# A vision-transformer layer on eight cores: values projected as rows and spread by copies in SBUF, experts on 42, 127 and 127 tokens, eight warming products

## The chip, the cores and the metric

The kernel runs on the 8 cores of one Trainium2 chip, each with an eighth of the 64 images and no traffic between cores. The time is in device microseconds (us) of the slowest core. PE is TensorE, ACT ScalarE, DVE VectorE, POOL GpSimd; SP is the engine that only issues DMAs here. Each engine works through its own list of instructions in order, and semaphores join the lists.

## The reference, cut to what matters

Sixteen-pixel patches of 64 images are normalised, projected to 256 features and normalised again; a class token and positions are added, which gives 37 tokens for each image. Then come two layers:

```python
h = ln(h + attn(h, Wq..Wo, bq..bo))          # 16 heads of 16, softmax over 37 keys
h = ln(h + attn2(h, W_qkv) + moe(h))         # attn2: no output projection
# moe: gate = softmax(h @ W_gate + b_gate); the two largest of 8 experts;
#      sum over them of gate_e * (h @ W_experts[e] + b_experts[e])
```

All is float32. The expert layer is computed densely, for all eight experts, and weighted with a row of eight weights that is zero but for two.

## The kernel before, in words

A core has 8 images, 296 tokens. Everything that is done by rows of tokens runs over three tiles of 2, 3 and 3 images (74, 111, 111 rows, `ROWS`); attention runs over pairs of images, `u` = 0 to 3 for the first layer and 4 to 7 for the second. Each engine's order is written out by hand, step by step with its tile or unit (`scores(5)`, `divide(2)`), and the order is what most of the change rewrites.

For a unit, PE makes the `scores` of two images side by side: the two images stand in the 64-column halves of the array (`AT` = 64), two groups of heads in its row halves. DVE's `less_max` subtracts the row maximum, ACT's `exps` exponentiates, PE's `turn_probs` turns the probabilities so that three heads with 37 keys each stand in 111 partitions (six blocks of heads, `BLOCKS`), ACT copies them out as `pT`, and PE's `outputs` multiplies them with `vbd`, a block-diagonal arrangement of the values, which carries a column of ones for the softmax sum. DVE's `divide` divides by it.

The values come to `vbd` by a way of four steps. `values_in(b)` on PE projects them transposed, features in partitions (batches of 2 and of 6 images); `values(b)` on ACT copies them out with their bias, three copies side by side; `turn_values(u)` on PE turns them back, four transposes for each pair; `block_values(u)` on DVE multiplies them with a mask into the blocks of `vbd`.

The expert products are made in three terms each of high and low parts in FP32R, tokens against weights of two experts at a time (512 columns): six matrix instructions for each tile and pair of experts. The low parts of tokens and of weights are subtractions on POOL (`tokens_rest`, `experts_rest`). DVE or ACT with POOL weigh the results and add them up: a tile's sum goes through the steps of `STEPS`, which DVE takes one after another (`add_offsets`, `add_experts`, `add_attended`, `add_side`). `add_attended` adds the second attention, which SP brings to rows with `put_rows`: for each pair four copies within SBUF, of 32 and 5 rows. `add_side` adds what POOL has summed from ACT's scaled products (`add_scaled`, line 385). `finish` and `last_normed` make the last norm, `store` writes a tile.

A float32 product stands in the profile as two matrix instructions, an FP32R product as one.

Of the kernel before, what the change touches and what calls it, by code (L numbers as in the profile page):

```python
# [46 lines left out]
BATCHES = ((0, 1), (1, 3))  # L47
# [6 lines left out]
VW = HD + 1  # L54
PAIRS = B // 2
# [6 lines left out]
PROBS = HEADS * S  # L62
TILE_PAIRS = ((0,), (1, 2), (2, 3))
CUT = 32
# [11 lines left out]
def vit_layer(nc, a):  # L76
    with ExitStack() as ctx:
# [14 lines left out]
        late = sb("late", [PAD, D + E])  # L92
        bo_row, bg_row = late[0:FULL, 0:D], late[0:FULL, D:D + E]
        be = sb("be", [E, D])
# [10 lines left out]
        vmask = cst[0:FULL, C_VM:C_VM + HEADS]  # L105
# [20 lines left out]
        v3 = sb("v3", [P, DC, B, FULL])  # L126
        vbd = sb("vbd", [FULL, B, HEADS * VW])
        prob = sb("prob", [LIVE, 2, PROBS + S])
        pT = sb("pT", [FULL, 2, len(BLOCKS) * PW])
# [3 lines left out]
        arow = sb("arow", [FULL, TILES, D])  # L133
# [8 lines left out]
        tok = sb("tok", [FULL, TILES, D])  # L142
# [7 lines left out]
        lg = sb("lg", [FULL, TILES, E])  # L150
        lmax = sb("lmax", [FULL, TILES])
        lsub = sb("lsub", [FULL, TILES, E])
        ge = sb("ge", [FULL, TILES, E])
        gsum = sb("gsum", [FULL, TILES])
        grec = sb("grec", [FULL, TILES])
        gate = sb("gate", [FULL, TILES, E])
        top = sb("top", [FULL, TILES, E])
        topi = sb("topi", [FULL, TILES, E], U32)
        topf = sb("topf", [FULL, TILES, TOP])
        iota = sb("iota", [FULL, E])  # L160
        chosen = sb("chosen", [FULL, TILES, TOP, E])
        comb = sb("comb", [FULL, TILES, E])
        combT = sb("combT", [E, TILES, FULL])
        acc = sb("acc", [FULL, TILES, D])
        scaled = sb("scaled", [FULL, 2, 2, D])
        side = sb("side", [FULL, TILES, D])
        y = sb("y", [PAD, TILES, D])
        stat4 = sb("stat4", [FULL, TILES, 6])
        mv4 = sb("mv4", [FULL, TILES, 2])
        rstd4 = sb("rstd4", [FULL, TILES])  # L170
        minus_half = sb("minus_half", [FULL, 1])
        var_eps = sb("var_eps", [FULL, 4, TILES])
# [5 lines left out]
        scaled_made, side_made, perm_made = map(sem, ("scaled_made", "side_made", "perm_made"))  # L178
        in_att = [sem(f"in_att{t}") for t in range(TILES)]
        acc_made = [sem(f"acc_made{t}") for t in range(TILES)]  # L180
# [32 lines left out]

        def score_banks():
# [12 lines left out]
        def batch_of(b):  # L227
            t0, t1 = BATCHES[b % len(BATCHES)]
            return t0, t1, ROW0[t0], ROW0[t1], IMAGE0[t0], IMAGE0[t1]

        def batch_with(u):
            return len(BATCHES) * (u // PAIRS) + (0 if u % PAIRS == 0 else 1)

        def units_of(b):
            return (1, PAIRS)[b % len(BATCHES)]

# [3 lines left out]
        def _(sp):  # L240
# [22 lines left out]

            def put_rows(p):

                sp.wait_ge(o_made, PAIRS + p + 1)
                for i in range(2):
                    image = 2 * p + i
                    t = max(k for k in range(TILES) if IMAGE0[k] <= image)
                    r0 = S * (image - IMAGE0[t])  # L270
                    for k0, k1 in ((0, CUT), (CUT, S)):
                        sp.dma_start(arow[r0 + k0:r0 + k1, t, :], osb[AT * i + k0:AT * i + k1, p, :]).then_inc(in_att[t], 16)

            def store(t):
                sp.wait_ge(yn_made, t + 1)
                sp.dma_start(a["out"][t, 0:LOADED[t], :], y[0:LOADED[t], t, :]).then_inc(in_out, 16)

            put_rows(0)
# [1057 lines left out]
```

## Time and profile before

| | |
|---|---|
| median of 3 runs | 94.63 us (94.51 to 94.70) |
| the profiled execution's own time | 94.49 us |
| its span, first to last instruction of the slowest core | 92.9 us |
| spans of the eight cores | 91.3 to 92.9 us |
| granted TensorE clock, mean of a core | 0.975 to 0.991 |
| PE / DVE / ACT / POOL busy, share of the span | 85% / 64% / 41% / 41% |

All times below are counted from the start of the span of the slowest core. 1.6 us of the execution's time lie outside the span. An engine's busy time says how much it had to do, not whether it set the end: for that one reads the chain of waits, which is followed back from the last instruction, and the idle time that stands before an instruction.

### The profile page before, as it was taken

To read this page: it belongs to the slowest core of one execution; us is meant where nothing else is said; L and a number is where in the kernel's file an instruction comes from. 1 tells how busy PE (TensorE), PEld (TensorE's weight loads), DVE (VectorE), ACT (ScalarE), POOL (GpSimd) and SP (SyncE) were. 2 spreads that over 40 slices of the span, in tenths; PEclk is the share of its full clock that TensorE was granted. 3 is DMA by queue.
4 is the path that set the end of the run, shared out by engine and by line. 5 is a ranking of instruction groups with operands and counts; after the bars stand their busy time and mean duration, and the time that the engine had idled before them with its cause. 6 is when DMAs were issued, how large, how long until landed. Compare 5 with 4: busy or idle time off the path is not lost.

```text
span 92.9 us, 2415 instructions; the slowest of 8 cores (91.3 to 92.9 us)
## 1 busy us (share of the span) xinstructions
PE 79.1 (85%) x706; PEld 61.9 (67%) x706; DVE 59.9 (64%) x163; ACT 37.8 (41%) x97; POOL 37.7 (41%) x82
## 2 busy tenths in 40 slices
PE   3992899899899987999999899999979999998000
PEld 2881687567899866869776579985747777676000
DVE  4352439367666569795677855599898684766740
ACT  3311225012679976855531567534352615051000
POOL 2082043435273799419306441620470048047030
PEclk9999999999999999999999999999999999999985
DMA  1489999998400000000000000000001012002001
GB/s 16 136 182 255 237 230 332 425 395 300 180 4 0 4 7 0 0 0 7 0 0 7 4 0 0 0 0 7 0 0 30 20 31 56 6 14 71 0 0 49
DMA packets 2718, 6.98 MB, mean 75 GB/s; under 512 B 417, under 2 KB 1522, under 8 KB 2578
## 3 DMA queue, kind: packets, MB, share of 16 engines
q1 hardware_dynamic: 2706, 6.84, 25.4%
q8 instruction: 6, 0.10, 0.5%
q14 instruction: 6, 0.05, 0.2%
HBM read 6.22 MB, written 0.31 MB: 70 GB/s over the span
## 4 chain that ended last, share of the span: by engine, by line
PE 45%; DVE 18%; issue 13%; POOL 9%; DMA 7%; ACT 1%; DVEq 1%; SPq 1%; POOLq 1%; ACTq 0%
PE ps L716 12%; DMA wp<-in_wp 7%; POOL side L385 5%; PE ps L649 5%; PE ps L763 4%; PE ps L777 4%; PE ps L658 4%; PE ps L737 3%; POOL rstd L325 2%; PE ps L686 2%; PE ps L751 2%; DVE vbd L1035 2%; PE ps L788 2%; DVE kz L1024 2%; PE ps L679 2%
## 5 line engine op out<-in xcount | busy, mean ns | idle before, releaser
L352 POOL TENSOR_TENSOR we_lo<-we,we_hi 128x512 fp32r<-128x512 f32 x8 | 10.0, 1277 | 4.5 <-ACT we_hi L494 4.5
L322 POOL TENSOR_SCALAR var_eps<-mv 111x1 f32<-111x1 f32 (+1 forms) x6 | 1.1, 191 | 17.5 <-DVE mv L1157 12.8
L716 PE MATMUL ps<-tT,wb 128*128 128x74 f32 (+1 forms) x48 | 8.0, 316 | 0.2
L716 PE MATMUL ps<-hT,wa 128*128 128x74 f32 (+1 forms) x48 | 7.8, 315 | 0.1
L716 PEld LDWEIGHTS ps<-hT,wa 128*128 128x128 f32 x48 | 7.3, 191 | 0.7 <-issue 0.7
L716 PEld LDWEIGHTS ps<-tT,wb 128*128 128x128 f32 x48 | 7.2, 191 | 0.7 <-issue 0.7
L520 ACT ACTIVATE scaled<-ps,comb 111x256 f32<-111x256 f32 (+1 forms) x12 | 5.0, 465 | 6.2 <-PE ps L824 6.2
L824 PE MATMUL ps<-we_hi,tT_hi 128*111 128x512 f32 (+1 forms) x22 | 7.5, 421 | 0.0
L463 ACT ACTIVATE prob<-prob 101x592 f32<-101x592 f32 x8 | 5.5, 693 | 4.0 <-DVE prob L1047 4.0
L824 PE MATMUL ps<-we_hi,tT_lo 128*111 128x512 f32 (+1 forms) x22 | 6.9, 394 | 0.0
L824 PE MATMUL ps<-we_lo,tT_hi 128*111 128x512 f32 (+1 forms) x22 | 6.9, 393 | 0.0
L1045 DVE TENSOR_REDUCE mx<-ps 101x16 f32<-101x592 f32 x8 | 6.2, 772 | 1.0 <-PE ps L751 1.0
L1035 DVE TENSOR_TENSOR vbd<-ps,cst 111x512 f32<-111x512 f32 x8 | 5.5, 683 | 2.1 <-PE ps L737 2.1
L1047 DVE TENSOR_TENSOR prob<-ps,mx 101x592 f32<-101x592 f32 x8 | 6.2, 776 | 0.8
L952 DVE BATCH_NORM_STATS2 stat<-xt 111x6 f32<-111x384 f32 (+1 forms) x6 | 3.1, 550 | 5.7 <-DMA xt<-in_xt 5.7
L530 ACT ACTIVATE xT<-ps,cst 128x111 f32<-128x111 f32 (+1 forms) x9 | 2.4, 342 | 10.0 <-PE ps L632 10.0
L763 PE MATMUL ps<-perm,prob 101*111 101x101 f32 x48 | 6.3, 267 | 0.0
L649 PE MATMUL ps<-wp,xT 128*111 128x256 f32 (+1 forms) x18 | 4.6, 390 | 2.0 <-DMA wp<-in_wp 1.8
L777 PEld LDWEIGHTS ps<-vbd,pT 111*37 111x37 f32 (+1 forms) x192 | 4.8, 114 | 2.2 <-issue 1.8
L469 ACT ACTIVATE pT<-ps 111x444 f32<-111x444 f32 x8 | 4.3, 542 | 4.5 <-PE ps L763 4.4
L751 PE MATMUL ps<-kz,qT 64*64 64x148 f32 (+1 forms) x128 | 5.8, 295 | 0.4 <-DVE kz L1024 0.3
L777 PE MATMUL ps<-vbd,pT 111*37 111x51 f32 (+1 forms) x192 | 5.6, 207 | 0.5 <-DVE osb L1058 0.5
(119 smaller groups left out, 169.9 us busy)
## 6 DMA issues: line engine op xcount, KB each, us to landing
we<-in_we SPq DMA_DIRECT2D x1, 2048.0 KB, 15.8
wp<-in_wp SPq DMA_DIRECT2D x2, 384.0 KB, 7.6
wa<-in_wa SPq DMA_DIRECT2D x1, 768.0 KB, 11.8
wb<-in_wb SPq DMA_DIRECT2D x1, 768.0 KB, 17.3
xt<-in_xt SPq DMA_DIRECT2D x2, 336.0 KB, 8.7
rows<-in_rows SPq DMA_DIRECT2D x1, 336.0 KB, 10.8
wa<-in_wa SPq DMA_DIRECT2D x1, 256.0 KB, 11.1
arow<-osb SPq DMA_DIRECT2D x8, 32.0 KB
```

Of the source, the lines that this page charges most:

```text
L352: pool.tensor_tensor(we_lo[:, i, cut], we[:, i, cut], we_hi[:, i, cut].bitcast(F32), ALU.subtract).then_inc(welo_made, 1)
L463: act.activation(p8, p8, ACT.Exp, scale=float(HD) ** -0.5).then_inc(exp_made, 1)
L520: act.activation(scaled[0:m, q, k, :], bank(EXPERT[pair % 2])[0:m, k * D:(k + 1) * D], ACT.Copy, scale=comb[0:m, t, e:e + 1]).then_inc(sca ...
L649: pe.matmul(bank(EMBED[t])[0:m, 0:D], xT[t][:, f, 0:m], wp[:, f, :], start=(f == 0), stop=False)
L716: last = pe.matmul(bank(to)[:, c * (n1 - n0):(c + 1) * (n1 - n0)], w[:, i, j * D + c * P:j * D + (c + 1) * P], src[:, i, n0:n1], start=(i ...
L751: last = pe.matmul(bank(SCORES + r)[AT * i:AT * i + m, c * KW:(c + 1) * KW], qT[GROUP * r:GROUP * (r + 1), c, n0:n0 + m], kz[GROUP * r:GRO ...
L763: last = pe.transpose(bank(PT)[0:FULL, b * PW:b * PW + LIVE], prob[:, u % 2, h0 * S:h0 * S + FULL], perm[:, :])
L777: last = pe.matmul(bank(O)[AT * i:AT * i + m, h0 * VW:(h0 + w) * VW], pT[0:w * S, u % 2, n0:n0 + m], vbd[0:w * S, 2 * p + i, h0 * VW:(h0 + ...
L824: last = pe.matmul(bank(b)[0:m, :], x[:, i, n0:n0 + m], w[:, i, 2 * pair * D:2 * (pair + 1) * D], start=(k == 0), stop=(k == len(terms) - 1))
L1035: dve.tensor_tensor(vbd[:, 2 * p:2 * p + 2, :].rearrange("p i (h v) -> p i h v", v=VW)[:, :, :, 0:HD], bank((QX, KX)[p % 2])[0:FULL, 0:2 * ...
L1045: dve.tensor_reduce(m16, score_banks(), AX.X, ALU.max).then_inc(max_made, 1)
L1047: dve.tensor_tensor(prob[:, u % 2, 0:PROBS].rearrange("p (g j k) -> p g j k", g=RG, k=S), score_banks(), m16.unsqueeze(3).to_broadcast([LI ...
```

## The change

Values: `value_rows_in(n, k)` projects the values of layer n with the tokens as the stationary operand, so that they come out as rows of tokens (2, 3 and 3 images, 256 columns); `value_rows(n, k)` on ACT copies them to `vrow`, 17 columns to a head with the ones already there; SP's `spread_values(n, image)` puts them into the blocks of `vbd` with three copies within SBUF for an image, 42 rows of 408 or 340 bytes each. The heads are reordered in the weights so that each copy is contiguous, keys stand 42 apart instead of 37 (five rows of another image meet probabilities that are zero), and `vbd` is cleared once at the start, as are `prob`, `vrow` and `combT` set. The value bias moves into `turned_outputs` (first layer; two activations for one) and into a ninth row of the expert offsets (second layer). `values_in`, `values`, `turn_values`, `block_values` are gone.

Experts: the token tiles of the expert part become 42, 127 and 127 (`MROWS`). The first is computed in plain float32, the two experts of a pair in the two 64-column halves; it has no high and low parts. Since tiles no longer match, SP's `move_tokens(t)` copies the normed tokens of tiles 1 and 2 to `tm` (three copies each) and `put_rows` cuts at the new borders.

Warming products: `keep_warm(4)` to `keep_warm(11)`, products of zeros with 256 columns, that wait for the last reader of their bank.

All orders are written anew. SP's list after the loads:

```
spread_values(0, 0..7), move_tokens(1), spread_values(1, 0..7), move_tokens(2),
put_rows(0), put_rows(1), put_rows(2), store(0), put_rows(3), store(1), store(2)
```

PE's list from the first transposed tokens on:

```
turn_tokens(0) shift(1) shift(2) keys_in(0) queries_in(0) value_rows_in(0,0) turn_tokens(1)
scores(0) turn_tokens(2) value_rows_in(0,1) keys_in(1) queries_in(1) keep_warm(4)
turn_probs(0) scores(1) outputs(0) value_rows_in(0,2) scores(2) turn_outputs(0) turn_probs(1)
project(0) outputs(1) scores(3) turn_probs(2) keep_warm(5) turn_outputs(1) outputs(2)
keep_warm(6) turn_normed(0) turn_probs(3) gates(0) turn_outputs(2) value_rows_in(1,0)
project(1) experts(0,0) outputs(3) keys_in(2) turn_outputs(3) queries_in(2) turn_normed(1)
project(2) gates(1) turn_weights(0) scores(4) value_rows_in(1,1) keep_warm(7) turn_normed(2)
offsets(0) value_rows_in(1,2) keys_in(3) queries_in(3) turn_probs(4) gates(2) turn_weights(1)
scores(5) experts(0,1) experts(0,2) outputs(4) scores(6) turn_probs(5) experts(0,3) outputs(5)
scores(7) turn_probs(6) experts(1,0) experts(1,1) outputs(6) offsets(1) turn_probs(7)
experts(1,2) outputs(7) turn_weights(2) experts(1,3) experts(2,0) offsets(2) experts(2,1)
experts(2,2) keep_warm(8) keep_warm(9) keep_warm(10) last_expert(0) last_expert(1) keep_warm(11)
```

The core of the diff:

```diff
+SPLIT = (0, 42, 169, B * S)
+MROWS = tuple(b - a for a, b in zip(SPLIT, SPLIT[1:]))
+KP = 42
+VROWS = 3 * KP
-PROBS = HEADS * S
+PROBS = HEADS * KP
+VTILES = (((0, 2), (2, 5), (5, B)), ((0, 2), (2, 5), (5, B)))
...
+            def spread_values(n, image):
+                k = max(j for j, (i0, i1) in enumerate(VTILES[n]) if i0 <= image)
+                r0 = S * (image - VTILES[n][k][0])
+                sp.wait_ge(row_v_sb, sum(len(x) for x in VTILES[:n]) + k + 1)
+                if n > 0:
+                    sp.wait_ge(o_ps, image // 2 + 1)
...
+                for j in range(KB):
+                    c0, c1 = SLOT0[j] * VW, (SLOT0[j] + len(SPREAD[j])) * VW
+                    sp.dma_start(vbd[KP * j:KP * (j + 1), image, c0:c1], vrow[r0:r0 + KP, n, k, c0:c1]).then_inc(in_v[PAIRS * n + image // 2], 16)
...
+            def move_tokens(t):
+                for k, n0, n1 in moved(t):
+                    sp.wait_ge(tok_made, k + 1)
+                    for a, b in sixteens(n1 - n0):
+                        r, q = n0 + a - ROW0[k], n0 + a - SPLIT[t]
+                        sp.dma_start(tm[q:q + b - a, t, :], tok[r:r + b - a, k, :]).then_inc(in_tm[t], 16)
...
-            pool.memset(prob[:, :, PROBS:], 0.0).then_inc(zeros_made, 1)
+            pool.memset(prob[:, :, :], 0.0).then_inc(zeros_made, 1)
+            pool.memset(combT[:, :, :], 1.0).then_inc(row_one, 1)
+            pool.memset(vrow[:, :, :, :], 1.0).then_inc(rows_set, 1)
+            pool.memset(vbd[:, :, :], 0.0).then_inc(blank_made, 1)
...
-            def values(b):
...
+            def value_rows(n, k):
+                i0, i1 = VTILES[n][k]
+                m, count = S * (i1 - i0), sum(len(x) for x in VTILES[:n]) + k
+                act.wait_ge(row_v_ps, count + 1)
...
+                act.activation(vrow[0:m, n, k, :].rearrange("p (h v) -> p h v", v=VW)[:, :, 0:HD],
+                               bank(VX)[0:m, 0:D].rearrange("p (h v) -> p h v", v=HD), ACT.Copy).then_inc(row_v_sb, 1)
...
             def keep_warm(k):
+                if TURN in held:
+                    pe.wait_ge(*held[TURN])
                 pe.matmul(bank(TURN)[:, 0:IDLE], idle[:, 0:P], idle[:, :], start=True, stop=True)
...
-            def turn_values(u):
...
+            def value_rows_in(n, k):
...
+                take(VX, row_v_sb, count + 1)
+                for i in range(DC):
+                    last = pe.matmul(bank(VX)[0:m, 0:D], src[:, i, S * i0:S * i1], w[:, i, 2 * D:3 * D], start=(i == 0), stop=(i == DC - 1))
...
             def outputs(u):
...
+                    pe.wait_ge(in_v[u], 16 * 2 * KB)
...
             def experts(t, pair):
...
+                if t == 0:
+                    pe.wait_ge(tT_sb, 1)
+                    pe.wait_ge(in_we, 16)
+                    for i in range(DC):
+                        for q in range(2):
+                            last = pe.matmul(bank(b)[AT * q:AT * q + m, 0:D], tT[:, i, n0:n0 + m], we[:, i, (2 * pair + q) * D:(2 * pair + q + 1) * D],
+                                             start=(i == 0), stop=(i == DC - 1))
+                    last.then_inc(ex_ps, 1)
+                    return
...
-            def block_values(u):
```

## Rows read from the trace of the kernel before

**Rows 1.** Busy time by stretches: stretch, length, each engine (instructions), granted clock, DMA.

```profile
21.80:60.20 38.40, 36.63 (x376) 31.07 (x377) 26.73 (x72) 23.55 (x59) 19.78 (x31) 1.00 0.07 24
60.20:88.30 28.10, 24.85 (x251) 17.98 (x249) 21.45 (x53) 8.93 (x22) 9.52 (x18) 1.00 0.08 20
88.30:92.90 4.60, 0.00 (x0) 0.00 (x0) 1.02 (x3) 0.00 (x0) 0.75 (x2) 0.68 0.09 25
```

**Rows 2.** The chain of waits, its end: start, duration, what.

```profile
85.06 0.75 POOL side L385
...
87.16 0.49 DVE acc L1148
```

**Rows 3.** The chain of waits, PE's products in it, without overlaps.

```profile
26.12 4.70 PE ps L716 x24
...
36.42 0.93 PE ps L788 x4
...
37.79 0.63 PE ps L777 x24
...
46.41 1.04 PE ps L716 x8
...
54.53 1.74 PE ps L716 x8
56.27 0.58 PE ps L763 x6
56.84 0.45 PE ps L737 x4
...
70.55 1.40 PE ps L824 x6
```

**Rows 4.** Timeline of PE: start, duration, line, operation, idle time before it.

```profile
16.75 1.05 PE L679 MATMUL ps<-gc,srow 3*74 3x256 f32 x4 [0.34 <-ACT gc L536]
...
21.83 1.98 PE L716 MATMUL ps<-hT,wa 128*128 128x74 f32 x16
...
41.02 0.71 PE L777 MATMUL ps<-vbd,pT 111*37 111x51 f32 x24
...
45.71 0.70 PE L777 MATMUL ps<-vbd,pT 111*37 111x51 f32 x24
```

**Rows 5.** Line 1035 (`block_values`) alone, by stretch: DVE busy (instructions).

```profile
60.20:88.30 28.10, 2.04 (x3) 1.00 0.08 20
```

**Rows 6.** Timeline of DVE.

```profile
49.67 0.41 DVE L1075 TENSOR_SCALAR tok<-z,mv,rstd 111x256 f32<-111x256 f32 x1
...
55.25 1.06 DVE L1148 SCALAR_TENSOR_TENSOR acc<-ps,comb,acc 74x256 f32<-74x256 f32 x2 [0.24 <-DVE acc L1119]
...
77.22 0.41 DVE L1124 TENSOR_TENSOR acc<-arow,acc 111x256 f32<-111x256 f32 x1
```

**Rows 7.** The issues of `put_rows` on SP: ns min/median/max of all 16.

```profile
L272 SPq DMA_DIRECT2D arow<-osb x16: 529/656/816, 68.9 to 83.7; - x16
```

**Rows 8.** Timeline of SP, the first copy of `put_rows`, then the first two together.

```profile
68.92 0.61 SPq L272 DMA_DIRECT2D arow<-osb  x1
68.92 1.47 SPq L272 DMA_DIRECT2D arow<-osb  x2
```

**Rows 9.** Timeline of SP, the longest issue.

```profile
4.12 1.27 SPq L256 DMA_DIRECT2D rows<-in_rows  x1
```

**Rows 10.** DMA engines busy, 68.9 to 71.3 us in 40 slices of 0.06 us (tenths).

```profile
DMA  0000000000000000000005663000000000010000
```

**Rows 11.** ACT's copy of 256 columns out of PSUM, shapes apart: count, busy, mean ns, idle before.

```profile
L520 ACT ACTIVATE scaled<-ps,comb 111x256 f32<-111x256 f32 x8 | 3.3, 469 | 6.2 <-PE ps L824 6.2
```

**Rows 12.** Timeline of POOL at the start.

```profile
1.06 0.16 POOL L290 MEMSET prob<- 101x74 f32 x1 [0.36 <-POOLq L1329]
1.15 0.10 POOL L291 MEMSET minus_half<- 111x1 f32 x1
...
6.21 0.19 POOL L331 TENSOR_SCALAR var_eps<-mv 74x1 f32<-74x1 f32 x1
```

More of the change, by code:

```diff
@@ L867, in _ @@
             queries_in(0)
+            value_rows_in(0, 0)
             turn_tokens(1)
-            values_in(0)
+            scores(0)
             turn_tokens(2)
-            scores(0)
+            value_rows_in(0, 1)
             keys_in(1)
             queries_in(1)
-            values_in(1)
-            turn_values(0)
+            keep_warm(4)
+            turn_probs(0)
             scores(1)
-            turn_probs(0)
-            turn_values(1)
             outputs(0)
+            value_rows_in(0, 2)
             scores(2)
@@ L883, in _ @@
             project(0)
-            turn_values(2)
             outputs(1)
+            scores(3)
             turn_probs(2)
-            turn_values(3)
+            keep_warm(5)
             turn_outputs(1)
-            scores(3)
+            outputs(2)
+            keep_warm(6)
             turn_normed(0)
-            outputs(2)
+            turn_probs(3)
+            gates(0)
+            turn_outputs(2)
+            value_rows_in(1, 0)
+            project(1)
+            experts(0, 0)
+            outputs(3)
@@ L892, in _ @@
             keys_in(2)
+            turn_outputs(3)
             queries_in(2)
-            turn_outputs(2)
-            gates(0)
-            turn_probs(3)
-            project(1)
-            outputs(3)
-            values_in(2)
-            turn_outputs(3)
-            scores(4)
-            project(2)
-            experts(0, 0)
-            turn_normed(1)
-            experts(0, 1)
-            turn_weights(0)
-            gates(1)
+            turn_normed(1)
+            project(2)
+            gates(1)
@@ L908, in _ @@
+            turn_weights(0)
+            scores(4)
+            value_rows_in(1, 1)
+            keep_warm(7)
             turn_normed(2)
             offsets(0)
-            values_in(3)
-            turn_probs(4)
-            turn_values(4)
+            value_rows_in(1, 2)
             keys_in(3)
             queries_in(3)
-            turn_values(5)
+            turn_probs(4)
             gates(2)
+            turn_weights(1)
+            scores(5)
+            experts(0, 1)
+            experts(0, 2)
@@ L1128, in add_side @@
                 dve.wait_ge(side_made, 3 * (t + 1))
-                dve.tensor_tensor(dst, side[0:ROWS[t], t, :], src, ALU.add).then_inc(acc_made[t], 1)
+                dve.tensor_tensor(dst, side[0:MROWS[t], t, :], src, ALU.add).then_inc(acc_made[t], 1)
             def add_experts(t, pair):
-                m, step = ROWS[t], f"e{pair}"
+                m, step = MROWS[t], f"e{pair}"
                 src, dst = step_of(t, step)
```

500 lines of the change are left out of this document (261 added, 239 removed).

## The prediction

> **What bounds the kernel now.** I read the windows first [rows 1]. From 21.8 to 60.2 us, from the first keys to the last queries, PE is busy 36.63 of 38.40 us at a granted clock of 1.00, and no other engine passes 27: PE's list sets the pace of this stretch. From 60.2 to 88.3 DVE and PE share it: PE 24.85, DVE 21.45 of 28.10. The chain of waits tells which one ends last [rows 2]: POOL's last addition of scaled experts ends at 85.81, DVE adds it, and DVE's two products with the last experts start at 87.16; PE has by then nothing left to do. From there to the end of the span, 5.7 us, comes a tail of norm and store that the change leaves alone. Before 21.8 the loads and the projection set the pace. So the sum has two terms: what PE's list loses up to the last queries, and what DVE's list loses behind them.
>
> **Prices on PE** [rows 3]. The chain counts a stretch of products without overlap. Key, query and value products of two images take 1.04 us, of six images 4.70/3 = 1.57 in the first layer and 1.74 in the second. Turning a pair of values takes 0.45, turning probabilities 0.58, an expert pair in high and low parts 1.40. Plain float32 with 256 columns: `project`, two products, 0.93. That is the price of one `value_rows_in`, and half of it, 0.465, that of one warming product.
>
> The experts in column halves are not in the trace. Done one after the other, the four products would cost 2 × 0.93 = 1.86; fully side by side 0.93. The nearest row is `outputs`: 24 instructions of 51 columns in column halves take 0.63 us, and at the rate of `project` (0.93/4 for 256 columns) they would take 1.11. The factor is 0.57, so I take 1.06.
>
> **Term one, 21.8 to 60.2.** Removed from PE: four `values_in`, 1.04 + 1.57 + 1.04 + 1.74 = 5.39; five of the eight `turn_values`, 2.25; `experts(0,0)` and `experts(0,1)`, 2.80; `turn_probs(4)`, moved behind the last queries, 0.58: 11.02 in all. Added: six `value_rows_in`, 5.58; the new `experts(0,0)`, 1.06; four warming products, 1.86: 8.50. Net -2.52. I charge the warming products in full; they stand where PE waits for DVE, and the 1.77 us of idle time in this stretch could hide nearly all of them, so this end is -4.4. If the column halves don't overlap it is -1.7. Ahead of the stretch, PE waits 0.34 us at `shift(0)` for ACT's copy of the projected rows [rows 4]; that copy moves ahead of two others on ACT, and PE has other work there, so -0.34. Term one is -2.86.
>
> **Term two, behind the last queries.** DVE loses three `block_values`, 2.04 [rows 5], and gets `add_experts(0,1)`, which stood ahead of this stretch, 1.06 [rows 6]: -0.98. PE must not be later: it loses 3 × 0.45 and 2 × (1.40 - 1.06), and gets 0.58 + 1.06 + 3 × 0.465, which is +1.0. Starting at 60.2 - 2.86 = 57.3 with 24.85 + 1.0 of work and waits in the share of term one's stretch (1.77/36.63, so 1.2), it ends at 84.4, and its next-to-last product group, the first that DVE needs, half of 1.40 before, at 83.7. DVE wants it at 87.16 - 3.84 = 83.3. So PE is level with DVE, give or take 0.4 that I leave to the range, and a faster DVE alone would bring nothing more.
>
> **What is costed at nothing, and its cover.** ACT loses the threefold copies of values and gets six copies of 256 columns, 0.47 each [rows 11], and four more activations in `turned_outputs`; it is idle for 14.9 of 38.4 us [rows 1]. If that cover were gone, the six would cost 2.8. POOL gets memsets of 1428 + 384 + 1632 + 2176 = 5620 elements a partition. Two rows give 0.16 us for 74 elements and 0.10 for one [rows 12], 0.8 ns an element beyond the start: 4.6 us, from 1.06 to about 5.8, while `deviation(0)` starts at 6.21 today, behind copies that move later. At the price of POOL's addition of 256 elements, 0.75 us or 2.9 ns each [rows 2], they would end at 17.5 and hold the statistics, and PE behind them, some 7 us. A memset reads nothing, so I take the first. DVE in stretch one loses five `block_values`; it was not the bound there.
>
> **The copies on SP** are the new long path. In the trace SP issues 16 copies within SBUF, 0.53 to 0.82 us each [rows 7]; the first, of 32 rows, takes 0.61, and the first two, of 32 and 5 rows, 1.47 together [rows 8], so the 5 rows are the dear ones. I take the row of 32 for the 42 rows, 0.61 and 0.03 between two: 0.64 a copy; ends 0.53 and 0.85, and far off the 1.27 of one load [rows 9]. The first copy's packets are done at 70.4 [rows 10], 0.9 behind its issue.
>
> First layer: today's first keys and queries end 1.98 behind 21.83 [rows 4]; less 0.34, plus 0.93 and ACT's 0.47, SP can start at 24.9. `outputs(2)`, at 41.02 now, comes to 40.0 by PE's list (two `values_in` and four `turn_values` out, three rows of values and two warming products in); its 18 copies may take 0.79 each. `outputs(3)`, 45.71 now, comes to 45.2; its 24 copies may take 0.81. At 0.64 both are covered.
>
> Second layer: SP first waits for the normed tokens of tile 1. They are made at 50.08 [rows 6], less 2.86 is 47.2, and two copies of `move_tokens(1)` make it 48.5. Behind stand 24 value copies, three of `move_tokens(2)` and then `put_rows`, whose tenth copy `add_attended(1)` needs; that DVE step stands at 77.22 [rows 6] and wants to be at 73.4. The thirteen others at 0.68 with their gaps take 8.8, the last lands 0.9 later: 15.2 us are left for the 24, 0.63 each. At 0.64 they are 0.2 late, which I round away. Here is the thin cover: behind `add_attended(1)` DVE's whole rest is queued, and every 0.1 us in the price of a copy costs 2.4 us.
>
> The Trainium skill (DMA: Bandwidth & Descriptors, Anatomy of one DMA) speaks against many small copies: it puts the fixed cost of a DMA near 2.0 us, where this trace has 1.5 from issue to the last packet [rows 8, 10], which doesn't show the semaphore's own arrival. By the page every copy would land 0.5 later, `add_attended(1)` 0.7 late, and the time would be 91.4.
>
> **The sum.** -2.86 - 0.98 = -3.84. The profiled execution took 94.49, inside 0.02 of the lowest of the three shown and 0.14 under their median; 94.49 - 3.84 = 90.65, so I say 90.7.
>
> **The rivals.** First, SP's queue holds the second layer, on the other side: the place is `put_rows` behind 24 value copies, the price 24 × (p - 0.63). At p = 0.79 it has eaten the gain, at 0.85, where the 5-row copies lie, it costs 5.3 and the time is 95.9, at 1.27 it is 106. For it: 42, like 5, is no multiple of 16, and no row has 42. Against: 14 of the 16 issues are not at the top, and 42 rows are nearer to 32.
>
> Second, a better case: the warming products fall into waits (-1.86), and the stalls of DVE behind 60.2 shrink with PE's earlier `outputs`. Of the 6.65 us in which DVE is not busy there [rows 1], a fifth gives -1.3: 87.5. Against: POOL's additions of scaled experts stay as they are.
>
> Third, the change shortens PE's list, but the end doesn't move: POOL's chain for the last tile, fed by ACT from PE, ends last [rows 2] and gives the gain back. It would need POOL 3.8 us later against PE than today: 94.5. Against: POOL is busy only 9.5 of 28.1 us there.
>
> Fourth, the clock. It is 1.00 while PE is busy and 0.68 in the last stretch, where PE has nothing to do [rows 1]. With 2 us less work in front of the same waits, and waits for copies added, it could fall to its lower level, 1.2 of 2.4 GHz, where products take twice as long: 5 us of work at that level add 5 us, 95.7. The Trainium skill (TensorE: Matmul & The Clock Gate, HAM oscillation) describes that: waits for data between bursts of products bring the lower clock back each time. I hold it unlikely, as no gap on PE as planned is longer than those that left it at 1.00.
>
> **How the numbers follow.** As summed, 89.3 to 91.9: 0.44. Better, 86.8 to 89.3: 0.14. Copies late, p between 0.68 and 0.78: 91.9 to 94.3, 0.19. Copies late beyond that, 94.3 to 100: 0.11. Gain given back, 94 to 95: 0.07, in equal parts faster, same and slower. Clock or memsets, 95 and more: 0.05. What differs by less than 0.2% can't be told from no change. Faster 0.44 + 0.14 + 0.19 + 0.02 = 0.79; same 0.04 with a little of the copies' case; slower 0.17. The range 87.6 to 94.4 leaves out half of the better case and the last two: some 0.2. The forecast's own range is 89.3 to 91.9.
>
> **What would show it.** Right: the last queries end near 57.3; `value_rows_in` at 0.93 and the new expert pair near 1.06; SP's value copies at 0.64 apart; `outputs` never waiting for a copy; DVE's last expert products at 83.3; the clock 1.00 to PE's end. Wrong: `add_attended(1)` or `outputs` released by a DMA; copies at 0.8; PE idle ahead of the warming products by more than they take; `deviation(0)` behind 7 us.

## The result, and the profile after

The changed kernel takes 104.63 us (median of 4 runs, 102.62 to 106.73) against 94.62 (94.51 to 94.70): 1.092 times as long, interval 1.079 to 1.105. The forecast was 90.7, in a range of 87.6 to 94.4. Some executions of any of these kernels, before too, take some per cent more with a few cores at a lower granted clock; ratios leave them out, and where a chip left too few others only medians are given.

The profiled execution took 105.19 us. Its cores end between 98.0 and 103.7 us; before, the slowest ended at 92.9. The page is of core 1, the slowest. Its clock by slices of 2.6 us in tenths, its DMA packets (2718 before), and the chain of waits by engine and by line:

```profile
PEclk9999999995799999955699999999999999556997
...
DMA packets 5775, 8.00 MB, mean 77 GB/s; under 512 B 3202, under 2 KB 4578, under 8 KB 5634
...
SPq 41%; PE 29%; DVE 9%; issue 9%; DMA 4%; POOL 3%; ACT 1%; POOLq 1%; DVEq 1%; ACTq 0%
SPq L319 32%; PE ps L917 5%; SPq L329 5%; PE ps L937 4%; PE ps L820 3%; SPq L337 3%; PE ps L722 3%; PE ps L733 3%; PE ps L800 2%; DMA arow<-osb 2%; DVE acc L1234 2%; DMA vbd<-vrow 2%; PE ps L872 1%; PE ps L742 1%; PE ps L714 1%
```

Two things stand out. SP's queue, hardly in the chain before, is 41% of it, and L319, the value copies, 32% alone. And the clock has three dents while PE still has work, where before it read 1.00 from 21.8 to 88.3 us [rows 1].

To see the first without the second, take core 2 of the same execution, whose granted clock stays at 1.00 up to 80 us. The timeline of SP there:

```profile
25.17 20.71 SPq L319 DMA_DIRECT2D vbd<-vrow  x24
45.98 5.63 SPq L337 DMA_DIRECT2D tm<-tok  x3
51.76 21.25 SPq L319 DMA_DIRECT2D vbd<-vrow  x24
73.12 2.08 SPq L337 DMA_DIRECT2D tm<-tok  x3
75.30 8.24 SPq L329 DMA_DIRECT2D arow<-osb  x12
```

The issues of the value copies and of `put_rows`, ns min/median/max, same core:

```profile
L319 SPq DMA_DIRECT2D vbd<-vrow x48: 757/761/1541, 25.2 to 72.3; - x48
...
L329 SPq DMA_DIRECT2D arow<-osb x16: 513/642/752, 75.3 to 86.7; - x16
```

A copy is issued in 0.76 us, and the queue gets through one in 0.87 in the first layer ((45.98 - 25.17)/24) and 0.89 in the second. The second layer's copies also start late, at 51.76 where the forecast had 48.5: the normed tokens of tile 1, which SP waits for, are made at 50.10, no earlier than before (50.08). `put_rows` costs what it did [rows 7] but starts at 75.30, and before at 68.92 [rows 8]. What waits for it, and PE around it, core 2; first the timeline of PE:

```profile
20.00 0.31 PE L752 MATMUL ps<-cst,pack 111*99 111x111 f32 x1 [0.73 <-POOL pack L418]
...
38.00 0.70 PE L861 MATMUL ps<-vbd,pT 126*37 126x51 f32 x24 [0.82 <-DMA vbd<-vrow]
41.67 0.70 PE L861 MATMUL ps<-vbd,pT 126*37 126x51 f32 x24 [1.01 <-DMA vbd<-vrow]
...
57.74 3.16 PE L800 MATMUL ps<-tT,wb 128*128 128x222 f32 x16
...
85.35 1.19 PE L917 MATMUL ps<-we_hi,tT_hi 128*127 128x512 f32 x2 [4.64 <-DVE y L1234]
86.34 1.05 PE L917 MATMUL ps<-we_lo,tT_hi 128*127 128x512 f32 x2
...
88.79 0.62 PE L917 MATMUL ps<-we_lo,tT_hi 128*127 128x512 f32 x2
```

And the timeline of DVE:

```profile
82.86 0.43 DVE L1210 TENSOR_TENSOR acc<-arow,acc 127x256 f32<-127x256 f32 x1 [2.11 <-DMA arow<-osb]
...
84.72 0.48 DVE L1234 SCALAR_TENSOR_TENSOR y<-ps,comb,acc 127x256 f32<-127x256 f32 x1
...
92.50 0.48 DVE L1234 SCALAR_TENSOR_TENSOR acc<-ps,comb,acc 127x256 f32<-127x256 f32 x1 [0.24 <-DVE acc L1210]
```

Read it as a chain. `add_attended(1)` waits for rows of `put_rows` and stands at 82.86, before at 77.22 [rows 6]. `add_experts(1,3)` is queued behind it on DVE (84.72). It reads the bank that `experts(2,1)` must have, so PE stops for 4.64 us, and when it starts again its pairs of products take 1.05 us in place of 0.62: the lower of the two clock levels, 1.2 of 2.4 GHz. The last experts reach DVE at 92.50, before at 87.16 [rows 2].

The two terms, on core 2: PE's first keys start at 21.63 (21.83 before [rows 4]) and its last queries end at 60.90 (57.74 and 3.16); before they ended at 60.29 (57.12 and 3.17 in its timeline). So term one is +0.61 in place of -2.86. From there to DVE's last experts it is 31.60 us against 26.87: term two is +4.7 in place of -0.98. Core 1, with its dents, ends 5.7 us after core 2.

### The profile page after: what moved, and what is told of

It is laid out like the page before. It is cut to its first block, busy times and chain, and to the rows that moved or that the text cites. A ratio compares the mean times of both kernels' runs of the same rounds, so it can differ in the third digit from the quotient of the medians.

```text
span 103.7 us, 2443 instructions; the slowest of 8 cores (98.0 to 103.7 us)
## 1 busy us (share of the span) xinstructions
PE 85.0 (82%) x690; PEld 64.0 (62%) x690; DVE 56.4 (54%) x155; ACT 36.8 (35%) x98; POOL 41.6 (40%) x76
## 4 chain that ended last, share of the span: by engine, by line
SPq 41%; PE 29%; DVE 9%; issue 9%; DMA 4%; POOL 3%; ACT 1%; POOLq 1%; DVEq 1%; ACTq 0%
SPq L319 32%; PE ps L917 5%; SPq L329 5%; PE ps L937 4%; PE ps L820 3%; SPq L337 3%; PE ps L722 3%; PE ps L733 3%; PE ps L800 2%; DMA arow<-osb 2%; DVE acc L1234 2%; DMA vbd<-vrow 2%; PE ps L872 1%; PE ps L742 1%; PE ps L714 1%
## 5 line engine op out<-in xcount | busy, mean ns | idle before, releaser
L917 PE MATMUL ps<-we_hi,tT_hi 128*127 128x512 f32 x14 | 5.6, 488 | 5.3 <-DVE y L1234 5.3
L601 ACT ACTIVATE scaled<-ps,comb 127x256 f32<-127x256 f32 (+1 forms) x12 | 5.2, 468 | 12.3 <-PE ps L917 11.6
L861 PEld LDWEIGHTS ps<-vbd,pT 126*37 126x37 f32 (+1 forms) x192 | 5.2, 116 | 5.1 <-issue 4.7
L861 PE MATMUL ps<-vbd,pT 126*37 126x51 f32 (+1 forms) x192 | 5.7, 209 | 2.9 <-DMA vbd<-vrow 2.6
L722 PE MATMUL ps<-idle 128*128 128x256 f32 x24 | 7.9, 445 | 0.0
L1119 DVE TENSOR_SCALAR kz<-kT,cst 128x148 f32<-128x148 f32 (+1 forms) x16 | 4.9, 371 | 4.4 <-ACT kT L525 4.4
L408 POOL TENSOR_TENSOR rstd<-var_eps,minus_half 111x1 f32<-111x1 f32 (+3 forms) x9 | 5.9, 654 | 1.3
L846 PE MATMUL ps<-perm,prob 101*126 101x101 f32 x48 | 6.2, 271 | 0.2
L846 PEld LDWEIGHTS ps<-perm,prob 101*126 101x126 f32 x48 | 4.9, 151 | 1.6 <-issue 1.5
L722 PEld LDWEIGHTS ps<-idle 128*128 128x128 f32 x24 | 5.2, 234 | 0.9
```

The lines of the kernel that those rows point to most:

```text
L408: pool.tensor_tensor(out[0:m, t:t + 1], var_eps[0:m, norm, t:t + 1], minus_half[0:m, :], ALU.pow).then_inc(signal, 1)
L722: pe.matmul(bank(TURN)[:, 0:IDLE], idle[:, 0:P], idle[:, :], start=True, stop=True)
L846: last = pe.transpose(bank(PT)[0:VROWS, b * PW:b * PW + LIVE], prob[:, u % 2, h0 * KP:h0 * KP + VROWS], perm[:, :])
L861: last = pe.matmul(bank(O)[AT * i:AT * i + m, h0 * VW:(h0 + w) * VW], pT[0:w * KP, u % 2, n0:n0 + m], spread_heads(2 * p + i, b, w), start ...
L917: last = pe.matmul(bank(b)[0:m, :], x[:, i, n0:n0 + m], w[:, i, 2 * pair * D:2 * (pair + 1) * D], start=(k == 0), stop=(k == len(terms) - 1))
```

## The experiments

**One copy by itself.** The kernel before, with three copies within SBUF of each of ten shapes added on SP where nothing follows them:

```
+sp.dma_start(probe[0:42, ...], h[0:42, 0, 0:102])   # and 32, 5, 48, 28, 14, 64 rows, 42 rows of 1024 bytes
```

> The kernel before with thirty idle copies within SBUF issued by SP between the first tokens and put_rows, three of each shape, into a tensor that nobody reads. Theory one (the price of a copy is set by how its rows divide among the DMA engines and how many there are): 32 rows at 0.53 to 0.61 us, 42 rows at 0.76, 5 rows at 0.75, 48 and 64 rows like 32 or a little more, 42 rows of 340, 408 and 1024 bytes alike. Rival (the price is set by bytes, or by the start partition): 42 rows of 1024 bytes dearer than of 408, or the copy from partition 37 to 42 dearer than the one from 0 to 0. The time stays that of before within 0.5 us under both, as SP is idle there.

The issues, ns min/median/max, of 32, 42, 42 (1024 bytes a row), 5, 48, 28, 14 and 64 rows, and of 42 rows from partition 37 to partition 42:

```profile
L282 SPq DMA_DIRECT2D probe<-h x3: 591/592/613, 24.5 to 25.8; - x3
L284 SPq DMA_DIRECT2D probe<-h x3: 747/765/869, 26.4 to 28.1; - x3
L288 SPq DMA_DIRECT2D probe<-h x3: 745/746/746, 31.3 to 32.9; - x3
L290 SPq DMA_DIRECT2D probe<-h x3: 668/669/697, 33.7 to 35.1; - x3
L292 SPq DMA_DIRECT2D probe<-h x3: 538/586/592, 35.8 to 37.0; - x3
L294 SPq DMA_DIRECT2D probe<-h x3: 745/772/813, 37.7 to 39.3; - x3
L296 SPq DMA_DIRECT2D probe<-h x3: 746/746/746, 40.1 to 41.7; - x3
L298 SPq DMA_DIRECT2D probe<-h x3: 592/593/1320, 42.5 to 44.5; - x3
L300 SPq DMA_DIRECT2D probe<-h x3: 747/797/807, 45.1 to 46.8; - x3
```

32, 48 and 64 rows cost 0.59; 14, 28 and 42 cost 0.75 to 0.77; 5 rows 0.67. Neither the bytes nor the number of rows sorts these shapes: the cheap ones are those whose rows are a multiple of 16. Another start partition changes little (0.80 against 0.77 for 42 rows, three copies each). The Trainium skill (DMA: Bandwidth & Descriptors, Why a DMA increments its semaphore by 16 and not by 1) has a rule that sorts these rows the same way: a copy from SP runs on the largest number of DMA engines, up to 16, that divides its rows, and the issuing sequencer itself writes the increments of the engines that stay out. By it 42, 28 and 14 rows all run on 14 engines, 5 on 5; that this writing is what takes the 0.16 us no run here shows.

**Shorter copies, all else as changed.**

```
-vbd[KP * j:KP * (j + 1), image, c0:c1], vrow[r0:r0 + KP, n, k, c0:c1]
+vbd[KP * j:KP * j + 32, image, c0:c1], vrow[r0:r0 + 32, n, k, c0:c1]
```

> The changed kernel with 32 rows instead of 42 in each value copy (the last keys of each image are left out of the second factor). Theory one (SP's queue of copies sets the time): issues at about 0.6 to 0.65 instead of 0.76 to 0.86, 24 copies in 15 us instead of 21, PE's waits for the copies in the first layer gone (1.8 us), put_rows 6 to 7 us earlier, 96 to 98 us. Rival (the granted clock and PE's list set it, the copies only go along): issues cheaper, but the time stays above 102.

97.05 us (95.25 to 98.64); before spread from 94.40 to 98.31 on that chip. No product waits for a copy any more. Its core 0, at 1.00 up to 80 us, ends at 91.9, before's at 91.8: on that core the change with cheap copies was still not faster. Five cores show a lower clock from 20 to 30 us, and PE still stops 1.6 us ahead of `experts(2,1)` on core 0.

**`put_rows` on ACT** (the function and its four calls moved from SP's program to ACT's).

> The changed kernel with the sixteen copies of put_rows issued by ACT in place of SP. Theory one: add_attended no longer waits behind 48 value copies, so the last layer's additions come 4 to 6 us earlier, PE's stop of about 5 us ahead of experts(2,1) shrinks, the clock holds, 97 to 100 us; the waits of the first layer (1.8 us) stay. Rival (the clock and PE's list): above 102. ACT has 3.5 of 10 us busy there, so its 16 issues at 0.65 should find room.

101.59 us (98.32 to 102.66). PE's stop ahead of `experts(2,1)` shrinks to 1.07 us on core 4, and its waits for the copies of the first layer stay (1.07 and 1.60): only the second half of the queue's cost goes.

**No warming products** (`keep_warm(4)` to `keep_warm(11)` taken out).

> The changed kernel without the warming products 4 to 11. If they hold the clock: more stretches below 1.00 and the time 1 to 3 us longer. If they only stand in the way (three of them lie on the path ahead of the last expert, 1.1 us): 103 to 104. Theory one (SP sets the time) expects little else: the same times of SP's issues within 1 us.

103.85 us (103.48 to 105.03), on another chip than the 104.63: in the time, neither their cost nor their use can be seen.

**The changed kernel once more**, beside the three that follow.

> The changed kernel itself once more, on the chip of the three kernels beside it. Theory one (SP's queue and the clock that falls in the stops it makes) and every rival: 102 to 106 us.

105.10 us, ratio 1.101 (1.095 to 1.106).

**The old values in the new order** (`values_in`, `turn_values`, `block_values` back, no value copies).

> The changed kernel with the values alone undone: transposed projection, turned back by PE, put in blocks by DVE, 42 keys apart; the experts on 42, 127 and 127 tokens, the warming products (all but two of them) and the new orders stay. Theory one (the copies are the cause of all the loss): SP is idle until move_tokens and put_rows, no wait for a copy, 92 to 95.5 us, no more than 1 us above before. Rival (the experts' tiles and the new order of the last stage cost by themselves, through PE's stop ahead of experts(2,1) and the lower clock behind it): 96 us and above.

110.8 us, 1.174 (1.170 to 1.179), far above the 92 to 95.5 of the theory and on the side of its rival (96 and above). My edit put the eight copies of ones ahead of `deviation(2)` on POOL, so that PE stopped 1.7 us at `turn_stats(2)`; all eight cores then fell to the lower clock within 20 to 40 us. A mishap that says little on the values, and it made the clock the suspect.

**Every third copy issued by ACT**, behind `value_rows` of its tile; then the same with `experts(2,1)` in a bank of the scores and without `keep_warm(8)` to `(10)`.

```
+act.dma_start(vbd[KP * j:KP * (j + 1), image, c0:c1], vrow[r0:r0 + KP, n, k, c0:c1])   # j = 2
```
```
+return SCORES if (t, pair) == (TILES - 1, 1) else EXPERT[pair % 2]
```

> The changed kernel with every third value copy issued by ACT, so that SP issues 16 instead of 24 in a layer: 16 x 0.86 = 13.8 us instead of 20.7. Theory one: as with copies of 32 rows, the first layer's waits gone, put_rows 6 us earlier, 95.5 to 98 us; ACT's 16 issues of 0.76 stand behind its own copies and may cost up to 1 us in the first layer. Rival (PE's list and the clock): above 101.

> The same with experts(2,1) written to a bank of the scores, which is free by then, instead of the bank that DVE's add_experts(1,3) must read first, and without the three warming products ahead of the last experts. Theory two (PE's stop ahead of experts(2,1) and the fall of the clock behind it are the rest of the loss: 1.5 us of stop and 1.5 us of slow products with copies of 32 rows): 2 to 3 us faster than third_on_act, clock 1.00 up to PE's end, 93 to 95. Rival (DVE sets the end anyway): less than 1 us.

102.61 us, 1.077 (1.067 to 1.086), and 101.03, 1.068 (1.063 to 1.073). The waits for copies go, and waits of 1.4 to 3.1 us for ACT's probabilities come instead, on every core; the free bank removes the stop at the end, and the 0.8% that it gives lie within the intervals.

**The start of before in the changed kernel** (DVE's order left, POOL's right), **and a late factor in the kernel before** (POOL).

```
 pixels_rest(2)                 deviation(1)
+pixel_mean(2)                  make_table()
 projected_stats(0)            +deviation(2)
 ...                            inverse_root(1, 0)
 centred(0)                     ones_in()
-pixel_mean(2)                 -deviation(2)
```
```
 make_table()
+pool.memset(spare[:, 0:1800], 0.0)
+pool.memset(spare[:, 1800:3600], 0.0)
 deviation(2)
```

> The changed kernel with the order of before at its start: pixel_mean(2) ahead of projected_stats(0) on DVE, deviation(2) ahead of inverse_root(1, 0) and of ones_in on POOL. Clock theory: the 0.7 us stop ahead of turn_stats(2) is gone, the granted clock of 20 to 30 us is 1.00 on all or nearly all cores (six of eight were at 0.83 or lower), and the time falls by 1 to 3 us, to 101.5 to 103.5 us; the queue of SP still holds the second layer, so no more than that. Rival, that the clock falls there for a reason of its own: no change, 104 to 105.5 us, and most cores at 0.83 again.

> The kernel before with one thing added: two memsets of 1,800 columns each on POOL (about 1.55 us each, worked out from 1.91 us for 2,176 columns in the changed kernel) between the table and deviation(2), so that TensorE finds the factor of turn_stats(2) missing for about 0.7 us, as in the changed kernel; no copy, no expert and no order is changed. Clock theory: in half of the cores or more the granted clock of 20 to 30 us falls to 0.83 or lower, where all eight cores of before show 1.00, and the slowest core ends 2 to 4 us later, 96.5 to 98.5 us. Rival, that a stop costs only its own length: the clock stays at 1.00 and the time is 94.6 to 95.4 us.

The first: 104.27 us (103.11 to 105.06), no gain in time, though only two cores of eight show a lower clock from 20 to 30 us where six, and three when repeated, did. The median of its cores' ends is 98.2 to 98.8 us, in the changed kernel 99.5 to 100.7, but the slowest core falls later, behind the waits for copies. The second: 97.76 us (96.80 to 98.39); three cores fell to 0.66 to 0.72 and end at 95.5 to 96.1, the five others at 93.2 to 94.1. But before itself spread from 94.15 to 103.24 there, and the trace doesn't bear the theory out: at `turn_stats(2)` the three cores that fell waited 0.23, 0 and 0.34 us, and the five that kept 1.00 waited 0.45 to 0.79. One group of products later the three waited 0.49 to 0.60, the five 0.34 to 0.40. So a lower clock in that stretch goes with some 2 us on a core, but which stop brings it, if one does, this run leaves open.

**No stops, with whole and with short copies.** The start of before, the free bank, no `keep_warm(8)` to `(10)`; in the second pair also `last_normed(1)` behind `add_experts(2,2)` on DVE.

```
-last_normed(1)
 add_offsets(2)
 add_experts(2, 2)
+last_normed(1)
```

> As copies_32_rows (the last ten rows of each block of 42 are left out, so that a copy is issued in 0.59 us), with the start in the order of before and with experts(2, 1) written to a bank of the scores, so that it needn't wait for add_experts(1, 3), and without the three warming products ahead of the last experts. If the price on SP and the stops that let the clock fall are all that is wrong with the change, the granted clock is 1.00 from 20 us to the last product on nearly all cores and the time is 90.5 to 92.5 us, what the sum of the prediction gave. Rival, that the chain from the scores to the normalized tokens holds TensorE whatever SP does: 93.5 to 95 us, as before, with TensorE idle for 1 to 2 us in each of the stretches 40 to 50 and 50 to 60 us.

> As copies_32_rows_no_stops (ten of each 42 rows are not copied), with last_normed(1) behind add_experts(2, 2) on DVE, which held add_offsets(2) up for 1.2 us. If DVE's order is what keeps the second term of the sum from showing, the end comes 0.6 to 1.3 us earlier, 92.9 to 93.6 us, and below the kernel before in each undisturbed comparison. Rival (the tail is held by the last products or by POOL): 94.2 us, no change.

> The changed kernel, its copies whole, with the start in the order of before, experts(2, 1) in a bank of the scores, no warming products 8 to 10, and last_normed(1) behind add_experts(2, 2) on DVE. Theory (the price on SP's queue is the larger part): SP still issues 48 copies at 0.86 us, put_rows ends as late as in the changed kernel, add_attended(1) waits, and the time is 99 to 102 us, 5 to 7 us above copies_32_rows_no_stops_2. Rival (the stops and the clock were the larger part, and SP's queue only their cause): 95 to 97 us, within 3 us of the kernel with short copies.

> The changed kernel with experts(2, 1) written to a bank of the scores, so that it doesn't wait for add_experts(1, 3); nothing else. Theory (the stop of 4 to 5 us ahead of experts(2, 1) is mostly the same lateness of put_rows that DVE waits for too): the stop is gone and the last products run early, but DVE's add_attended(1) still waits for its rows, so the end moves by 1 to 3 us, to 101.5 to 103.5 us. Rival (the stop and the half clock behind it are the loss): 5 us or more less, 97 to 99.5 us.

The first took 94.20 us (93.86 to 95.14), its cores 89.9 to 92.8: where its rival had it, above the forecast. The other three ran on one chip beside before (94.34 to 94.91): short copies 92.82, 0.977 (0.972 to 0.983); whole copies 99.54, 1.049 (1.043 to 1.056); the free bank alone 103.04, 1.071 (1.065 to 1.077). So ten rows in each copy cost 6.7 us, with what follows from them, and nothing else differs between the two kernels; the free bank alone is 1.6 below the 104.63 of another chip, whose four runs lie 4.1 apart. SP's queue, core 2, which shows 1.00 from 20 to 80 us in both, with whole and then with short copies:

```profile
25.41 20.31 SPq L323 DMA_DIRECT2D vbd<-vrow  x24
...
51.97 21.40 SPq L323 DMA_DIRECT2D vbd<-vrow  x24
...
75.67 8.24 SPq L333 DMA_DIRECT2D arow<-osb  x12
```

```profile
24.41 16.13 SPq L323 DMA_DIRECT2D vbd<-vrow  x24
...
49.66 17.24 SPq L323 DMA_DIRECT2D vbd<-vrow  x24
...
69.15 8.27 SPq L333 DMA_DIRECT2D arow<-osb  x12
```

`put_rows` starts 6.5 us later with whole copies. Of that, 1.0 stood there before the first copy (25.41 against 24.41), 1.3 came in through the first layer, where `outputs` waits 0.70 and 1.08 us for copies and so the tokens come later, and 4.2 are the 24 copies of the second layer (21.40 against 17.24). `add_attended(1)` and the last experts on DVE, same cores, whole and then short:

```profile
83.32 0.43 DVE L1213 TENSOR_TENSOR acc<-arow,acc 127x256 f32<-127x256 f32 x1 [2.30 <-DMA arow<-osb]
...
90.46 0.48 DVE L1237 SCALAR_TENSOR_TENSOR acc<-ps,comb,acc 127x256 f32<-127x256 f32 x1 [0.24 <-DVE acc L1213]
```

```profile
77.48 0.42 DVE L1213 TENSOR_TENSOR acc<-arow,acc 127x256 f32<-127x256 f32 x1
...
84.64 0.48 DVE L1237 SCALAR_TENSOR_TENSOR acc<-ps,comb,acc 127x256 f32<-127x256 f32 x1 [0.24 <-DVE acc L1213]
```

Both are 5.8 us later, and only with whole copies does DVE wait for `put_rows`. And the clock, same chip, same stretch from 20 to 30 us, core 1 of `free_bank` (start as changed) and of `no_stops` (start of before), timeline of PE:

```profile
19.83 0.31 PE L756 MATMUL ps<-cst,pack 111*99 111x111 f32 x1 [0.73 <-POOL pack L422]
...
21.46 3.05 PE L804 MATMUL ps<-hT,wa 128*128 128x74 f32 x16
24.30 1.91 PE L824 MATMUL ps<-wa,hT 128*74 128x256 f32 x4
```

```profile
20.33 0.26 PE L756 MATMUL ps<-cst,pack 111*99 111x111 f32 x1
...
21.91 2.01 PE L804 MATMUL ps<-hT,wa 128*128 128x74 f32 x16
23.75 1.03 PE L824 MATMUL ps<-wa,hT 128*74 128x256 f32 x4
```

Behind a stop of 0.73 us the same products take half as long again to nearly twice as long. Counted over the profiles of all kernels that keep the new values, the cores that show a granted clock under 0.95 in a stretch of ten microseconds:

| profiles | from 20 to 30 us | from 30 to 80 us |
|---|---|---|
| before | 0 of 8 | 0 of 8 |
| start as changed, a stop of 0.7 us at `turn_stats(2)` (8 kernels) | 37 of 64 | |
| start of before (7 kernels) | 3 of 56 | |
| `outputs` waits for copies (7 kernels) | | 24 of 56 |
| PE waits 1.4 us and more behind ACT's copies: two kernels with every third, one with thirteen | | 18 of 24 |
| PE waits for no copy, and for ACT up to 1.54 us (5 kernels) | | 0 of 40 |

Each kind of stop goes with a lower clock in its row, in 37 of 64, 24 of 56 and 18 of 24 cores. But neither the place nor the length of a stop alone decides. Of the 24, ten fall at 39 to 46 us, in or behind the waits for copies, and fourteen only at 53 to 57, behind a wait of 1.14 to 1.16 us for ACT's `tT` ahead of `gates(1)`, which is 0.95 to 0.97 in the kernels of the last row. And with eight and with thirteen copies on ACT (below) PE waits 1.2 to 1.5 us for probabilities at 31 to 33 us, and none of these 16 cores falls there. So that stops lower the clock is likely, but which ones do is not shown. The three cores of 56 that fell at the start without that stop (two of `start_as_before`, one of `eight_on_act`) are not explained.

**The old values with the start of before** (the copies of ones behind `inverse_root(1, 2)`).

> The changed kernel with the values of before (projected transposed, turned by TensorE, put in blocks by DVE, no copy on SP), as values_undone, but with the start in the order of before and the eight copies of the ones moved behind inverse_root(1, 2) on POOL, so that no stop stands ahead of turn_stats(2). Theory (the stop at the start cost that run some 8 us through the clock): the granted clock of 20 to 40 us is 1.00 and the time is 100 to 104 us, by 7 to 11 us below values_undone. Rival, that the old values do not fit between the new orders whatever the clock: 107 us or more.

104.77 us (104.56 to 106.67): 6 us less than `values_undone`, 0.8 beyond the forecast. Five cores keep 1.00 from 20 to 30 us. Cores 3, 4, 5 and 7, at a mean clock of 0.97 and more, still end at 98.2 to 99.1, where before's cores end at 91.3 to 92.9: with the old values the new order is slow at that clock too. Where these 6 us go was not taken apart.

**Whole copies, some issued by ACT where it was idle** (`no_stops`; the third block of ten, thirteen or eight images).

```
+third_block(0, (2, 3))     # behind value_rows(0, 1); likewise behind turned_probs(3), queries(3), exps(5)
```

> As no_stops, all rows copied, but ten of the 48 copies are issued by ACT where its timeline showed it idle for about a microsecond (images 0 to 3 of the first layer, 0, 1, 2, 3, 5 and 6 of the second; the last third of each). Theory (only the price on SP's queue is missing): SP is done 3.4 us earlier in layer 1 and 8.6 us earlier in all (ten times 0.86), no output waits for its copies for more than 0.3 us, put_rows no longer holds DVE, and the time is within 1.5 us of copies_32_rows_no_stops_2, 93 to 94.5 us. Rival (ACT gives back what SP gains): 96 to 99 us, with TensorE waiting for probabilities of ACT.

> As ten_on_act with three more copies on ACT, image 4 of the first layer and images 4 and 7 of the second. If SP's queue were still the limit, the time falls by a further 0.5 to 1.5 us below ten_on_act; if ACT has become the limit it rises by 0.5 to 2 us.

> As ten_on_act, but ACT issues eight copies: images 2 and 3 of the first layer where they were, images 0 and 1 of the second where they were, 2 and 3 behind queries(3), and 5 and 6 behind exps(5) and no longer ahead of keys(3); images 0 and 1 of the first layer are back on SP. Theory: the waits for hT (0.78 us) and for the spread keys (1.07 us) go, and the time is 0.8 to 1.8 us below ten_on_act, 93 to 94 us where nothing disturbs, below the kernel before. Rival: SP's queue, two copies longer in layer 1, holds an output again and takes the gain back, 94.6 us or more, with a wait of 0.5 us or more for the copies.

Ten: 1.006 (0.998 to 1.014), its lowest run 94.63, above the 93 to 94.5 that was forecast. Thirteen: 97.64 us, 1.034 (1.029 to 1.039), ACT gives back what SP gains. Eight: 94.66 us, above its forecast of 93 to 94, 0.997 (0.988 to 1.006), lowest 93.53 against 94.31 for before. With eight, core 2, timeline of PE, the waits that are left:

```profile
31.46 0.71 PE L869 MATMUL ps<-perm,prob 101*126 101x101 f32 x6 [1.54 <-ACT prob L560]
...
52.21 0.58 PE L903 MATMUL ps<-cst,tT 128*127 128x8 f32 x4 [0.96 <-ACT tT L583]
```

No product waits for a copy, but one waits 1.54 us for probabilities behind ACT's copies (1.19 to 1.54 on the eight cores). The change can be had whole at the time of before, with the start, the bank and the order mended; that it beats it is not shown.

## Why the prediction was wrong

**The step that failed: "0.64 a copy", by which "both are covered".** I priced a copy of 42 rows by the row of 32, as the nearer one, and it takes 0.76 with a pitch of 0.87 to 0.89. The first rival gave the mechanism, its place and the sign that told it, that 42 like 5 is no multiple of 16; at p = 0.88 its formula, 24 x (p - 0.63), gives +6.0, and the ten rows alone measure +6.7. That the two lie so close is partly luck. With short copies the second layer's pitch is 0.72 (17.24/24), by the formula 2.2 us late, and nothing waits: `add_attended(1)` has 7.2 us of DVE's list behind it there, in place of 9.9 before, so the cover was thicker than reckoned. On the other side the formula leaves out the first layer, where the budgets of 0.79 and 0.81 were passed too, `outputs` waited 0.8 and 1.0, and the second layer's copies started later for it. I gave this rival 0.19 and 0.11. The row that decided was in sight: the first two copies, of 32 and 5 rows, took 1.47 together against 0.61 for the first [rows 8], so the trace had both kinds.

**The second: "no gap on PE as planned is longer than those that left it at 1.00".** The plan did not hold the gaps that came: 0.73 us at `turn_stats(2)`, where `deviation(2)` now stands behind `inverse_root(1,0)` and `ones_in` on POOL, an edit I did not cost; 0.8 to 2 for copies; 4.6 ahead of `experts(2,1)` for a bank. The fourth rival, which I held unlikely, came on top of the first. The Trainium skill (TensorE: Matmul & The Clock Gate, HAM oscillation), whose account stood beside that rival, has waits between bursts bring the lower clock back each time; here stops were followed by it in 37 of 64 and 24 of 56 cores, so in kind, but not each time. Undoing the start, taking another bank, dropping three warming products and moving one DVE step takes 104.63 to 99.54, 5.1 us across two chips; how much of that is clock and how much the stops themselves is not separated.

**Term one was too large.** In `copies_32_rows_no_stops_2`, core 2, with a clock of 1.00 from 20 to 80 us, the windows from first keys to last queries and from there to DVE's last experts, and behind them the same two of before:

```profile
20.87:58.61 37.74, 34.77 (x348) 27.00 (x348) 23.93 (x69) 20.53 (x55) 16.77 (x27) 1.00 0.14 40
58.61:84.64 26.03, 23.82 (x258) 17.59 (x256) 20.78 (x50) 11.23 (x27) 12.40 (x20) 1.00 0.11 30
```

```profile
21.83:60.29 38.46, 36.72 (x377) 31.14 (x378) 26.79 (x73) 23.55 (x59) 19.84 (x31) 1.00 0.07 24
60.29:87.16 26.87, 24.76 (x251) 17.89 (x249) 20.40 (x51) 8.93 (x22) 9.43 (x18) 1.00 0.08 20
```

PE's work is 1.95 less than the 36.72 of before in that stretch (forecast -2.52; what makes the difference was not taken apart), but its idle time grew from 1.74 to 2.97: 0.97 of it for ACT's `tT` ahead of `gates(1)`, in the chain from the attended rows to the normed tokens. So the stretch is only 0.72 shorter, and so on every core (37.74 to 37.76 us against 38.43 to 38.50). Its start lies 0.96 earlier on this core, but over the cores it varies by more than that (20.36 to 21.83 before, 19.95 to 21.13 here); the medians, 21.21 and 20.88, are 0.33 apart where the forecast had 0.34. With that term one is -1.05 against -2.86. Of the warming products "hidden" in idle time, as the second rival had it, there is no sign.

**Term two came out near its number once nothing was late, but not by its mechanism**: from the last queries to DVE's last experts 26.03 us (58.61 to 84.64) against 26.87, -0.84 for -0.98, on every core within 0.05. The sum had DVE's work shrink by 0.98, and it grew, from 20.40 to 20.78: `add_side(0)` and `add_attended(0)` take 1.09 and 0.89 us, before 0.41 each. What shrank is DVE's idle time, from 6.47 to 5.25, so the near hit is luck. The two additions, first here, then before:

```profile
73.82 1.09 DVE L1218 TENSOR_TENSOR acc<-side,acc 42x256 f32<-42x256 f32 x1
...
75.09 0.89 DVE L1213 TENSOR_TENSOR y<-arow,acc 42x256 f32<-42x256 f32 x1 [0.17 <-DVE acc L1218]
```

```profile
72.16 0.41 DVE L1129 TENSOR_TENSOR acc<-side,acc 74x256 f32<-74x256 f32 x1
...
74.02 0.41 DVE L1124 TENSOR_TENSOR y<-arow,acc 74x256 f32<-74x256 f32 x1
```

The hit also needed DVE's order mended: as changed, `last_normed(1)` waits 1.18 for POOL with `add_offsets(2)` behind it, and moving it took the kernel from 94.20 to 92.82 (two chips, each with some 1.3 us between its lowest and highest run or more, so the size is rough).

**In detail:** `value_rows_in` took 0.93 as forecast (26.21 to 27.14 on core 2 of after, where the next group starts), and the memsets of POOL were hidden (`deviation(0)` at 6.59, before 6.21, and PE not late for it). The expert pair in column halves shows 1.06 to 1.07 from its first start to its last end, but the 1.06 of the forecast was a price without overlaps. Counted so, in the chain of waits of core 2 of `copies_32_rows_no_stops_2`, two pairs take 1.86, 0.93 each: the halves ran fully side by side. The 2.0 us of a DMA that the prediction takes from the Trainium skill (DMA: Bandwidth & Descriptors, Anatomy of one DMA), stated there for DMAs issued by GpSimd, fit these of SP better than its own 1.5: the 32-row value copies land 1.8 us behind their issue, those of `move_tokens` mostly 1.8 to 2.0.

Added up: 90.65, plus 2.2 of the sum not there (92.8; the two terms, -1.05 and -0.84 in place of -2.86 and -0.98, are 1.95 of it), plus 6.7 for the price of a copy and what it brings (99.5), plus 5.1 for the stops and the clock (104.6). These are differences of medians, the last one across chips, so that they add up proves nothing.

## What to carry to other kernels

Price a DMA by a row whose count of rows has the same divisors: 32, 48 and 64 rows are one kind, 42 another, and in a queue of 24 the difference of 0.16 us is 4 us and more. When the price of a serial queue decides, work out the time at the dear end before taking the near row, and give that case the weight that an unseen price deserves. A stop of PE can go with a loss larger than its length: look at the granted clock behind it on every core, since only some fall, and the slowest one sets the time. A number that comes out right is no proof of its mechanism: look whether the work or the wait that was to shrink did.

## What the runs showed that I had not expected

The issue of a copy within SBUF costs 0.59 us for 32, 48 and 64 rows and 0.75 to 0.77 for 14, 28 and 42, for 42 rows whether a row has 408 or 1024 bytes. A stop of 0.7 us on PE is followed by the lower clock in 37 cores of 64 and by nothing in the others, which run the same products before and behind it; waits of 1.2 to 1.5 us in another place are followed by it in none of 16. What tells these cases apart is open.
